# Another written-out order for the softmax's units in a four-layer block on one core

## The chip, the cores and the metric

The kernel runs on one core of a Trainium2 chip. The metric is the time of one execution on the device, in microseconds (us); lower is better. A core has a matrix engine (TensorE, PE in the profile; its weight loads are PEld), a vector engine (VectorE, DVE), a scalar engine (ScalarE, ACT), GpSimd (POOL) and a sync engine that issues DMAs (SyncE, SP). Each engine executes its own instructions in the order in which they are written, and waits where an instruction needs what another engine has not finished.

## The reference

The input x is 2 x 1024 x 512, in f32 throughout. Four layers follow each other, each on a layer norm of x and added to x:

```
x = x + attn_a(layernorm(x))   # 4 heads of 128: causal sigmoid(4 * scores), no softmax
x = x + ffn(layernorm(x))      # routing = softmax(x @ gate.T) over 8 experts
                               # out = (x * (routing @ in_scale)) @ sign(W).T * (routing @ out_scale) + bias
x = x + attn_b(layernorm(x))   # 32 heads of 16, one key and value head for all; below
x = x + ffn(layernorm(x))      # the same weights again

def attn_b(h):                 # this is the "softmax" of the text
    qkv = h @ Wqkv
    scores = einsum("bqhd,bkd->bhqk", q, k) * 16 ** -0.5
    scores = where(causal, scores + slope[head] * (pos_k - pos_q), -1e30)
    return einsum("bhqk,bkd->bqhd", softmax(scores), v) @ Wo
```

## The kernel before, in words

The two batches run one after the other. x of a batch lies in SBUF as eight tiles of 128 rows. Layers work on halves of four tiles (`c` = 0, 1). `l` numbers the norms: 0 before attention a, 1 before the first FFN, 2 before attention b, 3 before the second FFN.

**One order for all engines.** `plan()` (L56) writes one list of events. Each engine walks through this list and takes from it what concerns it, so the list is the order of every engine's queue. A *unit* is a piece of work whose matmuls go to a PSUM buffer which then one engine empties: `who` says which, "act" or "dve". A *step* has no such buffer.

**The rings.** Nearly all units use the ring "pair": three PSUM buffers of 128 x 1024, given out in turn. Before its matmuls, a unit waits on TensorE until the unit three places earlier in the ring has been emptied (`room`, L886). Units of the kinds mt, ot, tt and wo share one further buffer (`single`), and aux[0] takes the sums over the keys.

**The softmax of attention b** works on eight blocks of 128 queries (`qt`). Keys reach up to the causal limit, so block qt has qt + 1 key blocks. For each block:

- `max` (letter M below): scores of 128 queries against up to 512 keys for two heads or more, with a mask added by two more matmuls on the diagonal; VectorE reduces them to a row maximum (L1335), 1024 elements per partition in most. Blocks 0 to 7 have 4, 8, 16, 16, 20, 24, 32 and 32 of them.
- `mt` (T): the maxima of 32 heads are transposed (L1072), VectorE splits them in two parts (L1347), and SP writes them by four small DMAs (L673) into rows of the query stack `qs`. The scores of this block's exps then come out with the maximum subtracted. The first exp of a block waits for these DMAs (L1078).
- `exp` (E): scores of 128 keys against 128 queries of 8 heads (L1082), ScalarE takes the exponential into one of six buffers `pb` (L881). A block has 4 (qt + 1) of them. From the seventh on, an exp waits for the `pv` that read its buffer before.
- `pv` (V): exps times values for two exps, eight matmul records, into aux[0] (L931). 2 (qt + 1) per block.
- behind the last `pv` of each half of the heads: ScalarE copies aux[0] (L796), `ot` transposes it (L1098), VectorE divides (L1354, L1359); after both halves `tt` transposes back (L1103), ScalarE copies (L869), and `wo` multiplies by the output weights (L1108), after which VectorE adds to x (L1364). These three are the letter S: ot, ot, tt, wo for each block.

`qs` has three places for pairs of blocks. Stacks 2 and 3 are moved into it during the softmax, behind the `mt` of blocks 1 (THIRD_BEHIND) and 4 (MOVE_BEHIND), by 28 DMAs each on SP's queue (L613 to L632). Maxima of blocks 4 and 6 wait for them (L1044).

**The order before** comes from `softmax_events`. For each step of a key block it lays down exp, max, pv, exp, max (GROUP_ORDER), with one more max behind if there is one, and `pv` two groups late (LAG). Maxima are placed backwards from the exp that needs them, at most three per group (MAX_RATE), four groups ahead (LEAD). mt, ot, tt and wo come one to three `pv` late (`put_off`). What has no room ahead of the first group (`first`: 19 maxima and the mt of blocks 0 and 1) comes before all exps.

**The FFN behind** (layer 4) begins inside the softmax for its first half: `tail` in `plan` is a list of steps, norm, turn (transposes of the normed x), gate, logits, soft, stats, rT, two ins, four outs, and for the next batch its first norm, turn and qT. From the 53rd `pv` of 72 on, one of them follows each `pv` (TAIL_AT). A norm is: bn_stats on VectorE (L1239), aggregation, a power on POOL (L722), subtract and multiply on VectorE (L1202); for norms 1 and 3 POOL then adds the bias to x (L728).

**Between the batches** the second half of the last FFN of batch 0 is mixed with attention a of batch 1: `sig` (scores and sigmoid, two key blocks per unit), `weigh` (times values), `va` (values, on POOL). In batch 1 the norm of the FFN's first half (1, 0) stands ahead of the norm of attention a's second half (0, 1). The FFN's outs are stored by SP (L662), and the next batch's x is loaded into the same tiles behind (L665).

Of the kernel before, what the change touches and what calls it, by code (L numbers as in the profile page):

```python
# [28 lines left out]
E = 8  # L29
# [15 lines left out]
LEAD = 4  # L45
MAX_RATE = 3
THIRD_BEHIND = 1
MOVE_BEHIND = 4
TAIL_AT = 52
KEYS_AT = 3  # L50
GROUP_ORDER = ("exp", "max", "pv", "exp", "max")
LAG = 2
# [3 lines left out]
def plan():  # L56
# [78 lines left out]
    for b in range(B):  # L135
        if b == 0:
            attn_a(b, 2, 3)
            step("va", b, 1)
            attn_a(b, 3, HA)
        else:  # L140
            step("weigh", b, 2)
            step("weigh", b, 3)
            norm(b, 1, 0)
            turn(b, 1, 0)
            norm(b, 0, 1)
# [49 lines left out]
        first, rest = softmax_events()  # L195

# [15 lines left out]
        for e in first:  # L212
            softmax(e)

# [7 lines left out]
        if b + 1 < B:  # L222
            tail += [lambda: None, lambda: norm(b + 1, 0, 0), lambda: None,
                     lambda: turn(b + 1, 0, 0), lambda: step("qT", b + 1, 0)]
        group = 0
        for e in rest:
            softmax(e)
            if e[0] == "pv":
                group += 1
                if group > TAIL_AT and tail:  # L230
                    tail.pop(0)()
            if e == ("unit", "ot", NT - 1, 1) and b + 1 < B:
                assert not tail
                step("va", b + 1, 0)
                attn_a(b + 1, 0, 1)
# [3 lines left out]
        if b + 1 < B:  # L239
            attn_a(b + 1, 1, 2)  # L240
        turn(b, 3, 1)
        unit("act", "gate", b, 1, 1)
        if b + 1 < B:
            sigs(b + 1, 2)
        unit("dve", "logits", b, 1, 1)
        step("soft", b, 1, 1)
        if b + 1 < B:
            step("weigh", b + 1, 1)
        unit("act", "rT", b, 1, 1)
        unit("dve", "ins", b, 1, 1, 0)  # L250
        unit("dve", "ins", b, 1, 1, 1)
        if b + 1 < B:
            unit("act", "sig", b + 1, 3, 0)
        outs(b, 1, *range(TPC, NT))
        if b + 1 < B:
            unit("act", "sig", b + 1, 3, 2)
# [12 lines left out]
def softmax_events():  # L269

    groups = [(qt, half, kt) for qt in range(NT) for half in range(2) for kt in range(qt + 1)]
    extra = [[] for _ in groups]
    at, room_left = len(groups), 0
    first = []
    for qt in reversed(range(NT)):
        start = qt * (qt + 1) - LEAD  # L280
        if at > start:
            at, room_left = start, MAX_RATE
        us = [("mt", qt)] + [("max", qt, c, g) for c in reversed(range(qt // TPC + 1))
                             for g in reversed(range(0, G, packed(qt, c)))]
        for u in us:
            if room_left == 0:
                at, room_left = at - 1, MAX_RATE
            (extra[at] if at >= 0 else first).insert(0, ("unit",) + u)
            if u[0] == "max":
                room_left -= 1  # L290
    ev = []
    waiting = []
    for n, (qt, half, kt) in enumerate(groups):
        ahead = extra[n]
        waiting.append((qt, half, kt))
        exps = [("unit", "exp", qt, half, kt, gp) for gp in range(2)]
        for what in GROUP_ORDER:
            if what == "exp":
                ev.append(exps.pop(0))
            elif what == "max" and ahead:  # L300
                ev.append(turned_later(ahead.pop(0)))
            elif what == "pv" and len(waiting) > LAG:
# [11 lines left out]
def turned_later(u):  # L314

    return ("late", 1, u) if u[1] == "mt" else u
# [1094 lines left out]
```

## Time and profile before

| | |
|---|---|
| median of 3 runs | 1020.7 us (1019.08 to 1022.06) |
| the profiled execution | 1028.76 us, span 1027.0 us from the first to the last instruction |
| busy share of the span | TensorE 86%, VectorE 59%, ScalarE 45%, POOL 11% |
| mean granted clock of TensorE | 0.953 of full |
| largest groups | exps on ScalarE 287.4 us (288), maxima on VectorE 244.2 us (216, 1181 ns each) and 93.9 us (88, 1122 ns each), `pv` on TensorE 153.9 us, `max` 144.2 us, exps 135.4 us |
| chain that ended last | TensorE 63%, VectorE 12%, ScalarE 11%, issue 9% |

A busy time is the union of an engine's intervals. Matmuls are pipelined, so TensorE's busy time contains the time in which a result still runs out while the next matmul has begun. "Idle before" is the time in which an engine had nothing running ahead of such an instruction; what stands behind the arrow ended it. The softmax of batch 0 lies between 174 and 493 us, that of batch 1 between 676 and 989 us.

### The profile page before, as it was taken

What the parts mean: (1) busy time and instruction counts of PE and PEld (TensorE: products, weight loads), DVE (VectorE), ACT (ScalarE), POOL (GpSimd) and SP (SyncE); (2) the same over time, 40 slices, a digit from 0 to 9 for tenths busy, and PEclk for the clock granted to TensorE, in tenths of its full rate; (3) what the DMA queues carried; (4) which work ended last, traced back from release to release, by engine and by line L of the source; (5) the groups of instructions that cost most, each with busy time, mean ns of one, the idle gap of its engine ahead of it and who ended that gap; (6) DMA issues with size and microseconds to landing.
All of it is one profiled execution on the core that took longest, in us unless ns stands there. A gap on an engine that the chain in (4) does not pass through costs nothing.

```text
span 1027.0 us, 13786 instructions
## 1 busy us (share of the span) xinstructions
PE 881.4 (86%) x5535; PEld 466.6 (45%) x5535; DVE 602.4 (59%) x886; ACT 457.2 (45%) x556; POOL 116.5 (11%) x166
## 2 busy tenths in 40 slices
PE   4989988788988889898877999879899889889966
PEld 3767654433433333344555675444333433333434
DVE  5533563867778778434461354567777786883214
ACT  2443231145555564766423423204455456557712
POOL 5322201000000000201323102110000000001020
PEclk9999999799999999998988999987999999999966
DMA  9000046230050000011020000635002200000101
GB/s 253 2 1 1 1 69 96 36 52 2 3 83 2 1 3 1 3 41 42 1 82 1 1 1 10 106 51 82 5 2 42 43 3 2 1 3 1 41 1 41
DMA packets 36729, 31.00 MB, mean 30 GB/s; under 512 B 9765, under 2 KB 31281, under 8 KB 36602
## 3 DMA queue, kind: packets, MB, share of 16 engines
q1 hardware_dynamic: 36624, 30.10, 14.9%
q8 instruction: 44, 0.72, 0.3%
q14 instruction: 19, 0.16, 0.0%
q10 hardware_dynamic: 42, 0.02, 0.0%
HBM read 8.61 MB, written 4.19 MB: 12 GB/s over the span
## 4 chain that ended last, share of the span: by engine, by line
PE 63%; DVE 12%; ACT 11%; issue 9%; POOL 3%; DMA 1%; ACTq 0%; SPq 0%; DVEq 0%; POOLq 0%
PE aux L931 12%; PE pair L1082 9%; ACT pb L881 8%; PE aux L1108 6%; PE pair L978 6%; PE aux L917 5%; PE pair L1016 5%; PE pair L1049 5%; DVE nmx L1335 3%; PE pair L969 3%; PE pair L1024 3%; DVE st L1239 2%; PE aux L1098 2%; DVE mx L1335 1%; POOL x L728 1%
## 5 line engine op out<-in xcount | busy, mean ns | idle before, releaser
L881 ACT ACTIVATE pb<-pair 128x1024 f32<-128x1024 f32 x288 | 287.4, 1026 | 234.6 <-PE pair L1082 138.5
L1335 DVE TENSOR_REDUCE mx<-pair 128x2 f32<-128x1024 f32 (+3 forms) x216 | 244.2, 1181 | 35.5 <-PE pair L1049 24.3
L1082 PE MATMUL pair<-qs,kst_all 64*128 64x512 f32 x576 | 135.4, 488 | 38.6 <-ACT pb L881 38.5
L931 PE MATMUL aux<-pb,vb 128*32 128x512 f32 x1152 | 153.9, 606 | 1.4 <-ACT xnT L796 1.4
L1049 PE MATMUL pair<-kst_all,qs 64*128 64x512 f32 (+3 forms) x768 | 144.2, 421 | 9.2 <-DVE nmx L1335 4.7
L1082 PEld LDWEIGHTS pair<-qs,kst_all 64*128 64x128 f32 x576 | 52.3, 186 | 135.9 <-ACT pb L881 78.6
L1335 DVE TENSOR_REDUCE nmx<-pair 128x2 f32<-128x768 f32 (+3 forms) x88 | 93.9, 1122 | 11.4 <-PE pair L1060 10.9
L722 POOL TENSOR_TENSOR rstd<-ve,neghalf 128x4 f32<-128x4 f32 x16 | 16.4, 1028 | 690.3 <-DVE ve L1189 690.3
L1049 PEld LDWEIGHTS pair<-kst_all,qs 64*128 64x128 f32 x768 | 71.9, 197 | 40.8 <-DVE mx L1335 19.5
L978 PE MATMUL pair<-work,xnT 128*128 128x512 f32 (+1 forms) x192 | 74.3, 530 | 4.5 <-DVE work L1248 4.2
L1016 PE MATMUL pair<-wT,h_split 128*128 128x512 f32 x256 | 69.3, 414 | 1.1 <-ACT h_split L844 1.1
L917 PE MATMUL aux<-work 128*128 128x128 f32 x576 | 66.8, 276 | 1.1 <-POOL work L748 1.1
L917 PEld LDWEIGHTS aux<-work 128*128 128x128 f32 x576 | 65.5, 192 | 1.8 <-ACT work L825 1.3
L969 PE MATMUL pair<-ident,xn 128*128 128x128 f32 x256 | 42.5, 337 | 25.3 <-DVE xn L1202 25.3
L1108 PE MATMUL aux<-wo,xnT 128*128 128x512 f32 x128 | 62.0, 629 | 1.8 <-ACT xnT L869 1.8
L807 ACT ACTIVATE xnT<-pair 128x1024 f32<-128x1024 f32 x28 | 27.8, 1022 | 79.0 <-PE pair L969 79.0
L1024 PE MATMUL pair<-xnT,wqkv 128*128 128x512 f32 x128 | 57.4, 599 | 4.9 <-ACT xnT L807 4.9
L1016 PEld LDWEIGHTS pair<-wT,h_split 128*128 128x128 f32 x256 | 47.0, 194 | 17.9 <-issue 7.8
L978 PEld LDWEIGHTS pair<-work,xnT 128*128 128x128 f32 x192 | 37.2, 205 | 36.0 <-issue 24.5
L969 PEld LDWEIGHTS pair<-ident,xn 128*128 128x128 f32 x256 | 38.4, 177 | 31.6 <-issue 31.1
L1364 DVE TENSOR_TENSOR x<-aux,x 128x512 f32<-128x512 f32 x16 | 11.1, 692 | 65.6 <-PE aux L1108 65.6
L1056 PE MATMUL pair<-after_q,place 64*128 64x128 bf16 (+2 forms) x352 | 48.8, 270 | 0.0
(149 smaller groups left out, 894.4 us busy)
## 6 DMA issues: line engine op xcount, KB each, us to landing
qs<-qT_hi SPq DMA_DIRECT2D x128, 64.0 KB, 2.4
x<-in_L_attn_a_x_dram SPq DMA_DIRECT2D x8, 512.0 KB, 4.7
qs<-narrow SPq DMA_DIRECT2D x32, 128.0 KB, 4.4
qs<-q_early SPq DMA_DIRECT2D x32, 64.0 KB, 2.4
qs<-h_split SPq DMA_DIRECT2D x32, 64.0 KB, 2.4
out_dram<-xn SPq DMA_DIRECT2D x4, 512.0 KB, 3.0
out_dram<-work SPq DMA_DIRECT2D x4, 512.0 KB, 2.9
signs<-in_L_ffn_weight_dram SPq DMA_DIRECT2D x1, 1024.0 KB, 7.6
```

Source lines behind the costliest of these rows:

```text
L881: eng.activation(pb[:, n % NPB, :, :], bank[:, :, :], ACT.Exp).then_inc(act_took, 1)
L917: mm = eng.matmul(aux[n % 2][:, lo:lo + P], aw[m % 2][:, i, lo:lo + P], va[:, i, h * P:(h + 1) * P], start=(i == 0), stop=(i == t))
L931: mm = eng.matmul(aux[0][j * QR:(j + 1) * QR, :], vb[:, kt, :], pb[:, exp_index[u["k"]] % NPB, i, :], start=(kt == 0), stop=(kt == qt), ti ...
L969: mm = eng.transpose(bank[:, kt // 2, at:at + P], xn[:, t, kt * P:(kt + 1) * P], ident[:, :])
L978: mm = eng.matmul(bank[:, i - i0, w:CH], xnT[:, h, i * P:(i + 1) * P], qT[:, h, c * CH + w:(c + 1) * CH], start=True, stop=True)
L1016: mm = eng.matmul(bank[:, 0, :], h[:, kt, t % TPC * P:(t % TPC + 1) * P], wT[:, kt, :], start=(h is h_hi and kt == 0), stop=(h is h_lo and ...
L1024: mm = eng.matmul(bank[:, 0, :], wqkv[:, kt, k * P:(k + 1) * P], xnT[:, kt, c * CH:(c + 1) * CH], start=(kt == 0), stop=(kt == KT - 1))
L1049: mm = eng.matmul(bank[:, i, a * w:(a + 1) * w], qs[mine, qt // 2 % NQS, g + a, qt % 2 * P:(qt % 2 + 1) * P], kst[qt // 2][mine, c * CH:c ...
L1056: eng.matmul(last[i][:, :, w - P:w], lower[mine, :], after_q[mine, :].unsqueeze(1).to_broadcast([HP, n, P]), start=False, stop=False, skip ...
L1082: mm = eng.matmul(bank[:, i, :], kst[qt // 2][mine, kt * P:(kt + 1) * P], qs[mine, qt // 2 % NQS, g:g + GQ, qt % 2 * P:(qt % 2 + 1) * P], ...
L1108: mm = eng.matmul(bank[:, 0, :], attT[:, kt * P:(kt + 1) * P], wo[:, kt, :], start=(kt == 0), stop=(kt == KT - 1))
L1335: eng.tensor_reduce(o, bank[:, :, 0:n * w].rearrange("p j (a w) -> p j a w", a=n), AX.X, ALU.max, negate=True).then_inc(dve_took, 1)
```

## The change

The generator of the order, with its constants, goes. In its place stand eight strings of letters, one letter for one unit or step; each letter takes the next of its kind (E, M, T, V, S as above, X the next step of the FFN behind). The same units exist as before: 144 E, 152 M, 8 T, 72 V and 32 S per batch. There are 15 X: the same steps up to outs, and the next batch's norm. The first X stands among the exps of block 5 (the sixth), the last ahead of the last three `pv`.

The next batch's turn and qT leave this list: the turn's two units stand behind the last ot and the last tt, and the sigs of attention a, which began behind the last ot, begin behind `wo`. In the mix that follows, weigh 0 and 1 and the sigs stand later. In batch 1 the norm (0, 1) with va now comes ahead of the FFN's norm (1, 0), as in batch 0. On SP the load of the next x is issued ahead of the store.

```diff
-LEAD = 4
-MAX_RATE = 3
+SOFTMAX_ORDER = (
+    "MMMMTMMMMEMMEMMEETMMMVMMMV",
+    "MEMMEMMMMVMEMMMEMSEEVTMEMSEMMVEMEMSMMMSMEMV",
+    "MMSEVMEMSEEMMSEMVEETMVMEMVMEMVMMMSEMMSEV",
+    "MEMVEMEMEMMEMVMEMVEMESEMEVTMEMVEMSMEMVMEMVMEV",
+    "MMMSEMESMVEMESMEMVEMSEMEMEMVEMVMMMSEMEVETMMVEMVEMESEMEMEMVEMEVMEMV",
+    "MMEVMEMSEMEXVEEEVEVEEMVMEMMEMMMEVMEMSMMXTMEVMMMSEEMVSEMEVMEMVMEXMEVEMEV",
+    "MEXSEMEVMEVMEEVEMVMEEVMEMSMEMVMEMVXMMESEMEVEMEVMEXEVEMXMEMVEMVEEETXXVV",
+    "SEEXXEXESVEEXEEVVEEEVXEESVEEEVEEVVEEESVEEESVEEVEEVEVEEXEVVVSSS",
+)
-TAIL_AT = 52
-GROUP_ORDER = ("exp", "max", "pv", "exp", "max")
-LAG = 2
...
         else:
+            for t in range(TPC, NT):
+                step("stats", b, 0, t)
             step("weigh", b, 2)
+            norm(b, 0, 1, 0)
+            step("va", b, 1)
             step("weigh", b, 3)
-            norm(b, 1, 0)
-            turn(b, 1, 0)
-            norm(b, 0, 1)
         turn(b, 0, 1)
...
-        if b == 0:
-            norm(b, 1, 0)
-        else:
-            step("va", b, 1)
+        norm(b, 1, 0)
         attn_a(b, HA + 1, HA + 2)
-        if b == 0:
-            turn(b, 1, 0)
+        turn(b, 1, 0)
...
         if b + 1 < B:
-            tail += [lambda: None, lambda: norm(b + 1, 0, 0), lambda: None,
-                     lambda: turn(b + 1, 0, 0), lambda: step("qT", b + 1, 0)]
-        group = 0
-        for e in rest:
+            tail.append(lambda: norm(b + 1, 0, 0))
+        for e in softmax_events():
+            if e[0] == "behind":
+                if tail:
+                    tail.pop(0)()
+                continue
             softmax(e)
-            if e[0] == "pv":
-                group += 1
-                if group > TAIL_AT and tail:
-                    tail.pop(0)()
-            if e == ("unit", "ot", NT - 1, 1) and b + 1 < B:
+            if b + 1 < B and e == ("unit", "ot", NT - 1, 1):
                 assert not tail
+                unit("act", "turn", b + 1, 0, 0)
+            if b + 1 < B and e == ("unit", "tt", NT - 1):
+                unit("act", "turn", b + 1, 0, 2)
+                step("qT", b + 1, 0)
                 step("va", b + 1, 0)
-                attn_a(b + 1, 0, 1)
...
+    steps = [(qt, half, kt) for qt in range(NT) for half in range(2) for kt in range(qt + 1)]
+    nexts = {
+        "E": [("unit", "exp") + g + (gp,) for g in steps for gp in range(2)],
+        "M": [("unit", "max", qt, c, g) for qt in range(NT) for c in range(qt // TPC + 1)
+              for g in range(0, G, packed(qt, c))],
+        "T": [("unit", "mt", qt) for qt in range(NT)],
+        "V": [("pv",) + g for g in steps],
+        "S": [("unit",) + u for qt in range(NT) for u in (("ot", qt, 0), ("ot", qt, 1), ("tt", qt), ("wo", qt))],
+    }
+    ev = [("behind",) if what == "X" else nexts[what].pop(0) for what in "".join(SOFTMAX_ORDER)]
...
                     eng.wait_ge(xf_added, tile_index(b, 1, t + 1) + 1)
+                    if b + 1 < B:
+                        eng.dma_start(x[:, t:t + 2, :], xv[b + 1, :, t:t + 2, :]).then_inc(x_loaded[t // 2], 16)
                     eng.dma_start(ov[b, :, t:t + 2, :], osb[1][t // TPC][:, t % TPC:t % TPC + 2, :]
                                   ).then_inc(stored[t // 2], 16)
-                    if b + 1 < B:
-                        eng.dma_start(x[:, t:t + 2, :], xv[b + 1, :, t:t + 2, :]).then_inc(x_loaded[t // 2], 16)
```

## Rows read from the trace of the kernel before

**Rows 1.** Stretches: us, busy us of PE, PEld, DVE, ACT, POOL; granted clock, DMA.
```profile
222.00:424.00 202.00, 178.02 (x1301) 73.77 (x1301) 153.55 (x174) 109.20 (x116) 2.40 (x3) 1.00 0.07 12
424.00:473.00 49.00, 46.25 (x287) 19.53 (x284) 16.11 (x30) 36.36 (x45) 3.62 (x3) 1.00 0.14 44
926.00:975.00 49.00, 46.25 (x288) 19.55 (x284) 14.87 (x27) 36.36 (x45) 3.65 (x3) 1.00 0.06 22
724.00:926.00 202.00, 177.90 (x1301) 73.76 (x1301) 153.57 (x174) 109.18 (x116) 2.37 (x3) 1.00 0.08 12
```
**Rows 2.** Waits from 222 to 424: who for whom, us in total, times, longest.
```profile
DVE x L1364 <- PE aux L1108: 19.5, 6, 3.5
...
PE pair L1082 <- ACT pb L881: 16.8, 37, 0.7
...
DVE mx L1335 <- PE pair L1049: 12.2, 15, 4.6
```
**Rows 3.** Timeline of TensorE, 405 to 424: start us, us, instructions [idle before].
```profile
408.21 0.50 PE L1082 MATMUL pair<-qs,kst_all 64*128 64x512 f32 x2
408.55 0.40 PE L1049 MATMUL pair<-kst_all,qs 64*128 64x512 f32 x2
...
410.37 0.49 PE L1049 MATMUL pair<-kst_all,qs 64*128 64x512 f32 x2
...
410.89 1.06 PE L931 MATMUL aux<-pb,vb 128*32 128x512 f32 x8
...
411.89 0.50 PE L1082 MATMUL pair<-qs,kst_all 64*128 64x512 f32 x2
...
421.25 1.98 PE L969 MATMUL pair<-ident,xn 128*128 128x128 f32 x16 [1.81 <-DVE xn L1202]
```
**Rows 4.** Timeline around block 5's `wo`: TensorE, then VectorE's addition.
```profile
385.38 3.70 PE L1108 MATMUL aux<-wo,xnT 128*128 128x512 f32 x8
389.01 0.50 PE L1082 MATMUL pair<-qs,kst_all 64*128 64x512 f32 x2
...
389.12 0.69 DVE L1364 TENSOR_TENSOR x<-aux,x 128x512 f32<-128x512 f32 x1 [2.96 <-PE aux L1108]
```
**Rows 5.** Groups of the FFN's steps, whole span: xcount | busy us, mean ns | idle before.
```profile
L1006 PE MATMUL pair<-narrow 64*128 64x256 f32 x64 | 11.5, 313 | 3.2 <-ACT narrow L836 3.2
L992 PE MATMUL pair<-fold,xn 128*128 128x8 f32 x64 | 8.7, 263 | 0.8 <-ACT xn L833 0.8
L985 PE MATMUL pair<-xnT,gateT 128*32 128x512 f32 x48 | 7.2, 674 | 4.9 <-ACT xnT L807 4.9
...
L1291 DVE TENSOR_TENSOR xn<-pair,xnT 128x1024 f32<-128x1024 f32 x4 | 4.9, 1224 | 5.4 <-PE pair L1006 5.4
```
**Rows 6.** Timeline of the softmax's start, batch 0: TensorE and SP's queue.
```profile
192.13 0.27 PE L1072 MATMUL aux<-ident,nmx 128*32 128x128 f32 x1 [2.80 <-DVE nmx L1335]
...
196.42 3.65 SPq L622 DMA_DIRECT2D qs<-narrow  x4
...
219.80 0.59 SPq L673 DMA_DIRECT2D qs<-mT_lo  x1
...
222.02 0.50 PE L1082 MATMUL pair<-qs,kst_all 64*128 64x512 f32 x2 [0.37 <-ACT pb L881]
```
**Rows 7.** Timeline of batch 0's tail: VectorE's stats and TensorE's turn for batch 1.
```profile
472.95 1.29 DVE L1239 BATCH_NORM_STATS2 st<-x 128x6 f32<-128x512 f32 x2 [3.71 <-DMA x<-in_L_attn_a_x_dram]
...
476.65 3.65 PE L969 MATMUL pair<-ident,xn 128*128 128x128 f32 x16 [3.58 <-DVE xn L1202]
```
**Rows 8.** Timeline between the batches: VectorE, POOL, TensorE.
```profile
529.00 2.47 DVE L1239 BATCH_NORM_STATS2 st<-x 128x6 f32<-128x512 f32 x4
...
540.06 1.01 POOL L722 TENSOR_TENSOR rstd<-ve,neghalf 128x4 f32<-128x4 f32 x1
541.80 3.65 PE L969 MATMUL pair<-ident,xn 128*128 128x128 f32 x16 [4.36 <-DVE xn L1202]
...
547.18 13.31 PE L978 MATMUL pair<-work,xnT 128*128 128x512 f32 x32 [1.73 <-DVE work L1248]
```

More of the change, by code:

```diff
@@ L193, in plan @@
         unit("act", "v", b, 0)
-        first, rest = softmax_events()
         def softmax(e):
@@ L211, in plan @@
         unit("act", "v", b, 1)
-        for e in first:
-            softmax(e)
         tail = [lambda: norm(b, 3, 0), lambda: turn(b, 3, 0), lambda: unit("act", "gate", b, 1, 0),
@@ L239, in plan @@
         if b + 1 < B:
-            attn_a(b + 1, 1, 2)
+            sigs(b + 1, 0)
         turn(b, 3, 1)
+        if b + 1 < B:
+            unit("act", "sig", b + 1, 1, 0)
         unit("act", "gate", b, 1, 1)
         if b + 1 < B:
-            sigs(b + 1, 2)
+            step("weigh", b + 1, 0)
         unit("dve", "logits", b, 1, 1)
@@ L247, in plan @@
         if b + 1 < B:
-            step("weigh", b + 1, 1)
+            unit("act", "sig", b + 1, 1, 2)
+            unit("act", "sig", b + 1, 2, 0)
         unit("act", "rT", b, 1, 1)
+        if b + 1 < B:
+            unit("act", "sig", b + 1, 2, 2)
         unit("dve", "ins", b, 1, 1, 0)
         unit("dve", "ins", b, 1, 1, 1)
-        if b + 1 < B:
-            unit("act", "sig", b + 1, 3, 0)
         outs(b, 1, *range(TPC, NT))
         if b + 1 < B:
-            unit("act", "sig", b + 1, 3, 2)
+            step("weigh", b + 1, 1)
+            sigs(b + 1, 3)
     return units, events
@@ L269, in softmax_events @@
 def softmax_events():
[L275 to L302, printed above, removed]
-                q2, h2, k2 = waiting.pop(0)
-                ev.append(("pv", q2, h2, k2))
-                ev += after(q2, h2, k2)
-        ev += [turned_later(u) for u in ahead]
@@ L307, in softmax_events @@
-    for q2, h2, k2 in waiting:
-        ev.append(("pv", q2, h2, k2))
-        ev += after(q2, h2, k2)
-    return first, put_off(ev)
-def turned_later(u):
-    return ("late", 1, u) if u[1] == "mt" else u
-def after(qt, half, kt):
-    if kt < qt:
-        return []
-    return [("late", 1, ("unit", "ot", qt, half))] + ([("late", 2, ("unit", "tt", qt)), ("late", 3, ("unit", "wo", qt))] if half == 1 else [])
-def put_off(ev):
-    out, late = [], []
-    for e in ev:
-        if e[0] == "late":
-            late.append([e[1], e[2]])
-            continue
-        out.append(e)
-        if e[0] == "pv":
-            for x in late:
-                x[0] -= 1
-            out += [x[1] for x in late if x[0] <= 0]
-            late = [x for x in late if x[0] > 0]
-    return out + [x[1] for x in late]
+    steps = [(qt, half, kt) for qt in range(NT) for half in range(2) for kt in range(qt + 1)]
@@ L341, in build @@
+    assert not any(nexts.values())
+    return ev
 def build(nc, x_in, bv_q, bv_k, bv_v, wqkv_in, wo_in, w_in, bias_in, gate_in, ics_in, ocs_in, cq_in, ramp_in, out):
@@ L661, in _ @@
                     eng.wait_ge(xf_added, tile_index(b, 1, t + 1) + 1)
+                    if b + 1 < B:
+                        eng.dma_start(x[:, t:t + 2, :], xv[b + 1, :, t:t + 2, :]).then_inc(x_loaded[t // 2], 16)
                     eng.dma_start(ov[b, :, t:t + 2, :], osb[1][t // TPC][:, t % TPC:t % TPC + 2, :]
                                   ).then_inc(stored[t // 2], 16)
-                    if b + 1 < B:
-                        eng.dma_start(x[:, t:t + 2, :], xv[b + 1, :, t:t + 2, :]).then_inc(x_loaded[t // 2], 16)
                 elif e[0] == "unit" and e[1]["kind"] == "mt":
```

## The prediction, made before the result was known

> **What bounds the kernel now.** I read the busy table by stretches first, then the waits inside its longest stretch, then the timeline of single steps there. Each batch spends most of its time in the softmax stage. In batch 0, the 202 us from the first exp of query block 2 to the first exp of block 7 hold 178.0 us of TensorE's busy time, 153.6 of VectorE's and 109.2 of ScalarE's; batch 1 repeats this to the tenth [rows 1]. No engine is full: VectorE idles 48.4 us. Behind it, from 424 to 473, no row maxima are left: TensorE is 94% busy and VectorE 33%. The waits name the holes of the long stretch: VectorE sits 19.5 us before the six additions of the output projection (`wo`), 12.2 us before maxima that TensorE has not issued, and TensorE 16.8 us at the head of its queue for a bank that an exp still occupies [rows 2]. TensorE executes in order and the three pair banks are handed out in order, so the written order decides who starves.
>
> TensorE's own steps, start to start, are 0.34 us for an exp unit, 0.52 for a maximum before a `pv` and 1.00 for a `pv` [rows 3]; between two maxima I take 0.35, so 0.42 on average. `wo` takes 3.63 from its start to the next unit's [rows 4].
>
> **The change in the long stretch.** I counted the letters of both orders between the exps of block 2 and block 7: 100 exps in each, 117 maxima before and 118 after, 50 and 51 `pv`, six `wo` and eleven `ot` each, and 2 against 9 of the FFN's steps. So the work stays; the seven extra FFN steps come in (gate, logits, soft, one stats, rT, two ins). On TensorE gate, logits and ins are 1.2 + 1.1 + 1.4 = 3.7 us busy by their groups [rows 5], rT's four transposes an estimated 0.5 (a quarter of the turn's 1.98, [rows 3]); some of that is pipelined, I take 3.5. TensorE's steps: 51 pv x 1.00 + 100 exps x 0.34 + 118 maxima x 0.42 + 6 wo x 3.63 + 17 transposed units x 0.58 + diagonals, T and the FFN's turn 9 + 3.5 = 179 us (173 before, 86% of 202; the 0.58 and the 9 are estimates from the same timeline). VectorE gains 7 us: four passes of 1.22 [rows 5], a stats and the routing's short ones: 160.6.
>
> Two routes to the new length. By VectorE: before, `wo` came after one exp, one max and a pv, so VectorE ran dry for 3 us each time (2.96 in [rows 4]; 19.5 / 6 = 3.25). Now five of six come behind MM or MMM (E in between for the sixth): three maxima are 3.5 us of reduces that start 0.54 after the first's issue, while `wo` ends 1.2 + 3.63 us after it, which leaves about 0.8 us. That frees 6 x 2.45 = 14.7 us. The long runs of exps without maxima behind each T are broken up or carry FFN work; I count half of the 12.2 us [rows 2]. 160.6 + 48.4 - 14.7 - 6 = 188. By TensorE: 179 us of steps at 86% would be 208, at the 94% of the stretch from 424 [rows 1] 190; at 90% 199. I take the middle of 188 and 199, 193.6: **-8.4 us per batch, -17**. The bounds: 208 (+6 each) if the new order is no denser than the old, 182 (-20 each) if TensorE is nearly never idle.
>
> By the Trainium skill's "Perfetto Trace Analysis", section "Identifying the Most-Contended Engine", TensorE's busy share does not tell how near it is to its limit, and its weight loads should be read instead. These are 73.8 us of 202 [rows 1], 37%, which would make VectorE the bound, and the sum would end at VectorE's 160.6 us (rival d). The trace bears the rule out halfway: busy shares do overlap here, but the steps above are taken start to start and have no overlap left in them, and they still fill 86%.
>
> **The start of the stage.** Exps now begin after 8 maxima instead of 19. That saves little, because SP's queue holds a chain: block 1's maxima are transposed at 192.13, behind them SP issues 28 DMAs of a query stack (from 196.42), then block 2's maxima (last issue 219.80), and block 2's first exp stood at 222.02 [rows 6]. This chain of 29.9 us stays in the new order. The transposition moves back a little, since four exps and a wait for block 0's rows now come ahead. Up to that exp the old order issues 35 maxima, the new one 34, so nothing is gained on the way. **+1.5 us per batch, +3.** The same kind of issue run hangs behind block 4's T (some 26 us to its last landing); 19 maxima, 14 exps and 6 pv now come before block 6's first maximum needs it, some 28 us of steps: hidden, at worst 2 us open.
>
> **Behind block 7's first exp.** The tail loses gate, logits, rT and ins (3.5 us of TensorE) and two `pv` (2.0). That stretch is 94% TensorE in both batches [rows 1], so this counts in full: -5.5 in each batch. In batch 0 it also loses the wait for the next batch's x: VectorE's stats stood 3.71 us for the load, TensorE 3.58 us, and the turn then ran 3.65 us in the stream [rows 7], against 1.98 for the same sixteen transposes elsewhere [rows 3]. Now twenty exps and nine `pv` lie between the steps that free x and the norm, so the load is hidden behind them, and the turn goes into the gaps of the last ot, tt, wo chain, where a sig unit was: -7.2. **Together -18.** If the gaps don't take the turn, 2 us come back. Of the two DMAs that change places on SP, the x load gains the issue time of one. The stores still come after the last T, so no row of maxima queues behind them on SP; the norm's rstd and bias additions meet a POOL that is busy for 2.4 us in the long stretch [rows 1].
>
> **Between the batches.** The norm of the second half for attention used to stand behind the FFN's norm: POOL added the bias first and gave its rstd at 540.06, TensorE turned from 541.80 and began the next scores at 547.18 [rows 8]. In the new order stats start when x's last tiles land (VectorE read them at 529.00 [rows 8]). With them, aggregation, POOL's 1.0 and the norm, the turn begins near 534, the scores near 539.5: -7.7. The FFN's turn (2 us) and about 1 us of sig units move behind, so **-5**; bounds 0 and -10. The first loads of weights, the first half of batch 0 and the last 38 us of the kernel stay as they are.
>
> **Sum.** +3 - 17 - 18 - 5 = -37. The profiled execution took 1028.8 us (span 1027.0), so the same one would take 992. The median of the runs before is 1020.7, 8 us less; I take the difference over: **984 us**.
>
> **Rivals.**
> (a) Denser than I think: TensorE at 98% of its steps, 182 us per long stretch: another -23, 961. For it: the tail reaches 94% with only ScalarE beside it. Against: every T and `ot` stalls an in-order queue.
> (b) No denser: the holes move, the long stretch stays at 86%, 208 us. Then +12 + 3 - 18 - 5 = -8, 1013. For it: three banks and two orders that are both served strictly in turn; TensorE's 16.8 us of waits for an exp's bank [rows 2] would only change their place.
> (c) Slower: runs of maxima hold TensorE. The new stretch has ten runs of three to five maxima (only exps and maxima counted), the old none above two. With full banks each maximum beyond the second waits for a reduce (1.18, against a step of 0.42): 15 x 0.76 = 11 us per batch; and behind each of the ten runs ScalarE has run dry and waits for an exp's 0.50 us of matmuls [rows 3] and a little more, an estimated 6 us together. If that lies on TensorE's path and `wo` gives nothing back, the stretch is 202 + 17: +34 + 3 - 18 - 5 = +14, 1035. It turns from gain to loss where the long stretch passes 212 us, 84% of TensorE's steps. Against: most of these runs end in `wo` or a `pv`, in which VectorE empties them.
> (d) VectorE alone bounds, and its queue closes up: 160.6 us [rows 1, 5], -41 per batch instead of -8.4, 919. Against: TensorE's 179 us of steps would have to fit into 160. The page of the Trainium skill cited above would have it so.
>
> **Chances.** Forecast 0.53 (968 to 1003), (a) 0.20, (b) 0.15, (c) 0.10, (d) 0.02. Range 957 to 1014: below lie (d) and a quarter of (a), above (c) and a little of (b), 0.2 in all. A measurement of this kernel tells some 0.3%, 3 us, from no change; by that, faster 0.84 (forecast, a, d and most of b), within 0.06 (the edges of b and c), slower 0.10.
>
> **What would show it.** Right: VectorE's wait before the `wo` additions down from 3.25 to about 1 us each; the stretch from block 2's to block 7's first exp at 185 to 200 us with seven more FFN steps in it; no wait of VectorE for x in batch 0's tail; batch 1's turn of the second half some 8 us nearer to the last out. Wrong: that stretch above 212 us, TensorE waiting at maxima for VectorE's reduces in sum above 15 us per batch, block 2's first exp more than 4 us later after block 1's T, or TensorE's clock below full in 222 to 424.

## The result, and the profile after

The changed kernel takes 950.1 us (median of 4 runs, 946.2 to 960.3) against 1020.2: ratio 0.931, 95% interval 0.927 to 0.935. Faster was right; the size was not: -70 us where -37 was forecast, 7 us below the range. The profiled execution took 960.31 us (span 958.6), the longest of the four.

The stages of the two profiled executions, cut at events of the timeline (batch 0 / batch 1; us):

| stage | before | after | difference | forecast |
|---|---|---|---|---|
| first maximum reduced to block 2's first exp | 45.1 / 45.2 | 43.2 / 44.9 | -1.9 / -0.3 | +1.5 / +1.5 |
| to block 7's first exp ("the long stretch") | 201.6 / 201.6 | 184.9 / 184.2 | -16.7 / -17.4 | -8.4 / -8.4 |
| to the last `wo` addition ("the tail") | 69.2 / 62.9 | 49.8 / 50.9 | -19.4 / -12.0 | -12.7 / -5.5 |
| batch 0's last `wo` addition to batch 1's first maximum | 186.0 | 187.0 | +1.0 | -5 |
| batch 1's last `wo` addition to the end | 38.5 | 36.8 | -1.7 | 0 |

The stretches that answer to [rows 1] (us, busy us of PE, PEld, DVE, ACT, POOL, granted clock, DMA share, GB/s), and one between the batches:

```profile
220.00:405.00 185.00, 182.33 (x1347) 78.34 (x1347) 157.81 (x184) 113.29 (x124) 6.00 (x5) 0.97 0.08 13
405.00:443.00 38.00, 38.00 (x232) 16.48 (x234) 13.86 (x30) 30.36 (x37) 1.02 (x1) 1.00 0.19 56
687.00:871.00 184.00, 181.16 (x1347) 77.79 (x1347) 158.02 (x184) 113.42 (x124) 5.99 (x5) 0.98 0.08 13
455.00:510.00 55.00, 43.77 (x211) 32.52 (x210) 25.63 (x52) 18.05 (x31) 15.34 (x26) 0.84 0.12 39
```

TensorE idled 24.0 us in the long stretch before (202 - 178.0); now 2.7 (185 - 182.3), with the FFN's early steps in it. In the tail it went from 94% busy to no gap at all in the 38 us from 405. VectorE's idle time fell from 48.4 to 27.2 us. The waits of the long stretch, for [rows 2] (who for whom: us, times, longest):

```profile
PEld pair L997 <- DVE mx L1283: 15.8, 27, 0.8
...
DVE x L1312 <- PE aux L1056: 6.8, 6, 3.5
...
DVE mx L1283 <- PE pair L997: 6.1, 14, 0.9
...
PE pair L1030 <- DMA qs<-mT_lo: 5.6, 2, 5.0
...
PE pair L997 <- DVE mx L1283: 0.6, 2, 0.3
```

The additions behind `wo` (L1312) wait 1.1 us each, not 3.25. TensorE's 37 waits of 16.8 us for an exp's bank have no row any more. The first row is TensorE's weight loads (PEld), which run ahead; the matmuls (PE) themselves wait 0.6 us at maxima for VectorE (the last row). The one long wait of PE, 5.0 us for a DMA, ends at 220.02, where the long stretch begins; it counts in the stage ahead of it.

That start, for [rows 6] (start us, us, instructions, idle before):

```profile
192.43 0.27 PE L1020 MATMUL aux<-ident,nmx 128*32 128x128 f32 x1 [0.39 <-DVE nmx L1283]
...
195.80 3.65 SPq L570 DMA_DIRECT2D qs<-narrow  x4
...
218.04 0.59 SPq L621 DMA_DIRECT2D qs<-mT_lo  x1
220.02 0.80 PE L1030 MATMUL pair<-qs,kst_all 64*128 64x512 f32 x2 [5.01 <-DMA qs<-mT_lo]
```

SP's chain is the old one: 27.6 us from block 1's transposition to block 2's first exp, 29.9 before; TensorE now stands in front of it for 5 us. Behind this wait the granted clock is 0.50 from 220 to 230 us and 1.00 from 230 to 260; the 0.97 of the long stretch comes from there.

Between the batches, for [rows 7, 8]:

```profile
460.37 4.94 POOL L676 TENSOR_TENSOR x<-x,bias_bc 128x512 f32<-128x512 f32 x4 [2.20 <-DVE xn L1150]
...
465.26 1.52 POOL L696 TENSOR_SCALAR_AFFINE_SELECT work<-work 128x128 f32<-128x128 f32 x6
...
466.40 4.61 PE L865 MATMUL aux<-work 128*128 128x128 f32 x20 [2.92 <-issue]
...
481.15 3.25 PE L964 MATMUL pair<-wT,h_split 128*128 128x512 f32 x8 [1.70 <-ACT h_split L792]
...
491.92 2.08 PE L964 MATMUL pair<-wT,h_split 128*128 128x512 f32 x8
...
504.39 1.98 PE L917 MATMUL pair<-ident,xn 128*128 128x128 f32 x16 [1.53 <-DVE xn L1150]
```

Batch 1's turn of the second half (504.39) now begins 10.4 us after the end of TensorE's last out, 18.7 before: the 8 us forecast. In this execution they are spent again: the first `weigh` stands 2.92 us, POOL having done the bias ahead of the masks, and TensorE's granted clock is low behind it (one out takes 3.25 us, later 2.08; 0.84 over the 55 us). Another run shows that the low clock does not always follow this wait (last section).

### The profile page after: what moved, and what is told of

It is laid out like the page before. It is cut to its first block, busy times and chain, and to the rows that moved or that the text cites. A ratio compares the mean times of both kernels' runs of the same rounds, so it can differ in the third digit from the quotient of the medians.

```text
span 958.6 us, 13786 instructions
## 1 busy us (share of the span) xinstructions
PE 864.5 (90%) x5535; PEld 464.2 (48%) x5535; DVE 601.0 (63%) x886; ACT 454.0 (47%) x556; POOL 116.8 (12%) x166
## 4 chain that ended last, share of the span: by engine, by line
PE 65%; DVE 16%; issue 8%; ACT 4%; SPq 3%; POOL 2%; DMA 2%; ACTq 0%; DVEq 0%; POOLq 0%
PE aux L879 12%; PE pair L1030 8%; PE pair L997 7%; PE pair L926 6%; PE aux L1056 6%; PE pair L964 5%; DVE nmx L1283 5%; PE aux L865 5%; DVE mx L1283 3%; PE pair L972 3%; PE pair L917 3%; DVE st L1187 2%; SPq L578 2%; DVE xn L1150 1%; ACT pb L829 1%
## 5 line engine op out<-in xcount | busy, mean ns | idle before, releaser
L829 ACT ACTIVATE pb<-pair 128x1024 f32<-128x1024 f32 x288 | 283.6, 1030 | 198.8 <-PE pair L1030 133.0
L879 PE MATMUL aux<-pb,vb 128*32 128x512 f32 x1152 | 151.9, 604 | 0.0
L1030 PE MATMUL pair<-qs,kst_all 64*128 64x512 f32 x576 | 127.9, 468 | 13.9 <-DMA qs<-mT_lo 11.3
L1030 PEld LDWEIGHTS pair<-qs,kst_all 64*128 64x128 f32 x576 | 52.1, 187 | 90.3 <-DVE mx L1283 29.9
L964 PE MATMUL pair<-wT,h_split 128*128 128x512 f32 x256 | 72.1, 426 | 2.9 <-ACT h_split L792 2.8
L865 PE MATMUL aux<-work 128*128 128x128 f32 x576 | 68.8, 281 | 2.9 <-issue 2.9
L865 PEld LDWEIGHTS aux<-work 128*128 128x128 f32 x576 | 67.6, 197 | 4.3 <-issue 3.8
L1056 PE MATMUL aux<-wo,xnT 128*128 128x512 f32 x128 | 62.9, 637 | 0.9 <-ACT xnT L817 0.9
L964 PEld LDWEIGHTS pair<-wT,h_split 128*128 128x128 f32 x256 | 48.4, 200 | 21.4 <-issue 8.4
L917 PE MATMUL pair<-ident,xn 128*128 128x128 f32 x256 | 37.2, 307 | 11.9 <-DVE xn L1150 11.9
L1150 DVE TENSOR_SCALAR xn<-x,mv,rstd 128x512 f32<-128x512 f32 x64 | 30.7, 544 | 22.3 <-POOL rstd L670 22.3
L879 PEld LDWEIGHTS aux<-pb,vb 128*32 128x32 f32 x1152 | 23.9, 108 | 42.4 <-issue 34.0
```

Source lines behind the costliest of these rows:

```text
L829: eng.activation(pb[:, n % NPB, :, :], bank[:, :, :], ACT.Exp).then_inc(act_took, 1)
L865: mm = eng.matmul(aux[n % 2][:, lo:lo + P], aw[m % 2][:, i, lo:lo + P], va[:, i, h * P:(h + 1) * P], start=(i == 0), stop=(i == t))
L879: mm = eng.matmul(aux[0][j * QR:(j + 1) * QR, :], vb[:, kt, :], pb[:, exp_index[u["k"]] % NPB, i, :], start=(kt == 0), stop=(kt == qt), ti ...
L917: mm = eng.transpose(bank[:, kt // 2, at:at + P], xn[:, t, kt * P:(kt + 1) * P], ident[:, :])
L964: mm = eng.matmul(bank[:, 0, :], h[:, kt, t % TPC * P:(t % TPC + 1) * P], wT[:, kt, :], start=(h is h_hi and kt == 0), stop=(h is h_lo and ...
L1030: mm = eng.matmul(bank[:, i, :], kst[qt // 2][mine, kt * P:(kt + 1) * P], qs[mine, qt // 2 % NQS, g:g + GQ, qt % 2 * P:(qt % 2 + 1) * P], ...
```

## The experiments

All are medians with the ratio to the kernel before, run beside it on the same chip; differences in us below are differences of these ratios, times 1020. Names with b_ edit the old order, with x_ the new one. "Stretch" and "tail" are the stages above, batch 0 / 1.

| run | us | ratio [95%] | stretch | tail |
|---|---|---|---|---|
| b_wo | 1016.7 | 0.993 [0.991, 0.995] | 198.0 / 198.0 | 68.9 / 59.7 |
| b_ffn | 1035.9 | 1.012 [1.008, 1.016] | 215.7 / 215.8 | 59.6 / 56.2 |
| b_both | 1023.4 | 1.001 [0.998, 1.003] | 209.2 / 209.1 | 59.6 / 56.2 |
| x_wo_back | 991.8 | 0.970 [0.964, 0.975] | 208.6 / 206.2 | 49.7 / 49.5 |
| x_ffn_late | 980.6 | 0.961 [0.959, 0.964] | 190.6 / 186.6 | 60.8 / 58.6 |
| x_max_half | 939.2 | 0.922 [0.919, 0.925] | 182.4 / 182.7 | 49.8 / 49.5 |
| b_max_half | 999.8 | 0.980 [0.979, 0.981] | 197.3 / 196.8 | 69.7 / 64.4 |
| x_wo_half | 940.0 | 0.919 [0.915, 0.923] | 179.2 / 181.3 | 46.8 / 46.1 |
| x_open_old | 965.6 | 0.944 [0.938, 0.951] | 184.9 / 184.6 | 49.8 / 51.2 |
| x_bias_late | 950.0 | 0.930 [0.922, 0.937] | 184.3 / 185.5 | 49.8 / 49.5 |
| x_start_old | 946.6 | 0.927 [0.919, 0.936] | 182.4 / 181.2 | 49.8 / 51.2 |
| x_third2 | 950.0 | 0.931 [0.924, 0.938] | 189.3 / 192.0 | 49.8 / 49.4 |
| b_alt | 1055.2 | 1.033 [1.029, 1.037] | 215.9 / 215.8 | 69.8 / 63.0 |
| b_alt_wo | 1043.3 | 1.022 [1.017, 1.027] | 210.0 / 210.0 | 70.6 / 64.4 |
| b_alt_all | 1037.9 | 1.016 [1.011, 1.020] | 214.0 / 214.0 | 59.6 / 57.9 |
| b_group | 1025.9 | 1.004 [1.001, 1.007] | 204.5 / 202.8 | 67.3 / 58.8 |
| b_apart | 1010.8 | 0.988 [0.983, 0.993] | 195.8 / 195.9 | 70.9 / 59.4 |
| b_apart_ffn | 1017.2 | 0.996 [0.993, 0.998] | 205.1 / 205.1 | 58.9 / 57.3 |

**One part of the change put into the old order.** The theories here: the gain is that of `wo`'s new place (projection), or that of exps and maxima in turn (alternation). b_wo moves `wo`, b_ffn the FFN's steps, b_both both.

```
b_wo    - return first, put_off(ev)
        + return first, wo_behind(put_off(ev))    # wo of blocks 0-5 waits for two more maxima
b_ffn   - if group > TAIL_AT and tail: ...        # one FFN step per pv from the 53rd on
        + BEHIND_AT = (31, 36, 40, 42, 49, 51, 52, 54, 54, 56, 56, 56, 57, 60, 67, ...)
        + for _ in range(BEHIND_AT.count(group)): ...
```

> The order before, with one thing of the new one: the output projections of blocks 0 to 5 come after the next two maxima instead of right behind a pv. Theory 'projection' (the gain comes from VectorE having maxima to reduce while TensorE multiplies by the output weights): VectorE's dry time before each of 12 additions falls from 3.25 to about 1.5 us, 20 us less: 1000. Theory 'alternation' (the gain comes from how exps and maxima follow each other all along, so that TensorE finds an emptied bank each time): at most 5 us less, 1015, since the 16.8 us of waits for an exp's bank stay.

> The order before, with only the FFN's steps at the places (counted in pv) where the new order has them, from the sixth block on. Theory 'FFN early' (these steps fill holes of the long stretch and shorten the tail behind block 7's first exp): 6.5 us of TensorE leave each tail and cost nothing earlier, 13 less: 1007. Theory 'alternation': what leaves the tail lengthens the long stretch, 0 to -4: 1018.

> The order before with both: projections after two maxima and FFN steps early. If these two make up the change, it comes near the new kernel's long stretch and tail, about 970. Sum of the two theories' own effects: 987. 'Alternation': 1010 to 1015.

`wo` alone gives 7 us, 3.6 in each stretch, near "alternation". The early FFN alone costs 13 us, and together they cancel; b_ffn and b_both are slower than any theory had them. Neither is the gain. In b_ffn the FFN's norm stands in VectorE's queue ahead of maxima, and TensorE stops for it (timeline, batch 0):

```profile
332.87 2.46 DVE L1240 BATCH_NORM_STATS2 st<-x 128x6 f32<-128x512 f32 x4
...
337.11 1.92 DVE L1203 TENSOR_SCALAR xn<-x,mv,rstd 128x512 f32<-128x512 f32 x4 [1.30 <-POOL rstd L723]
...
339.57 3.48 DVE L1336 TENSOR_REDUCE mx<-pair 128x2 f32<-128x1024 f32 x3
...
340.84 0.80 PE L1050 MATMUL pair<-kst_all,qs 64*128 64x512 f32 x2 [5.97 <-DVE mx L1336]
```

From 332.87 VectorE does no maximum for 6.7 us; TensorE stands for 5.97 of them and finds a lower clock behind it, as the next window says (us, busy us by engine, clock, DMA, GB/s):

```profile
342.00:382.00 40.00, 36.80 (x279) 15.77 (x271) 20.63 (x26) 22.60 (x25) 2.11 (x2) 0.90 0.01 2
```

In the new order only two maxima are issued between the start of the same norm and 334.67, where VectorE takes up maxima again; TensorE goes on with exps and `pv` (timeline, batch 0):

```profile
328.59 2.46 DVE L1187 BATCH_NORM_STATS2 st<-x 128x6 f32<-128x512 f32 x4
...
332.33 0.50 PE L1030 MATMUL pair<-qs,kst_all 64*128 64x512 f32 x2
...
332.83 1.92 DVE L1150 TENSOR_SCALAR xn<-x,mv,rstd 128x512 f32<-128x512 f32 x4 [1.30 <-POOL rstd L670]
...
333.62 1.06 PE L879 MATMUL aux<-pb,vb 128*32 128x512 f32 x8
...
334.67 3.54 DVE L1283 TENSOR_REDUCE mx<-pair 128x2 f32<-128x768 f32 x4
```

**One part taken out of the new order.** x_wo_back puts each `wo` of the long stretch back behind a `pv`; x_ffn_late puts all FFN steps behind block 7's T.

```
x_wo_back   - "...EMEMSMMMSMEMV"      x_ffn_late  - "...EVMEMVMEXMEVEMEV", "MEXSEMEV..."  (all X)
            + "...EMEMSMMMMEMVS"                  + "...TVXVX", "SEEEESVXEEEEVXVXEEEVX..."
```

> The new order with the projections of blocks 0 to 5 put back right behind a pv (five in front of the run of maxima that hid them, that of block 0 behind the next pv). 'Projection': VectorE runs dry for 2.3 us more at ten to twelve of them, +23: 973. 'Alternation': +6 at most, 956.

> The new order with the FFN's steps taken out of blocks 5 and 6 and put behind block 7's T, one per pv as the old order had them (the next batch's norm stays last). 'FFN early': the tail takes back gate, logits, rT and ins and TensorE's waits there, +10 per batch, and the long stretch gives back 3.5: +13, 963. 'TensorE is busy all the time in both places': it doesn't matter where the steps stand, +3 at most: 953.

Each costs far more than it brings in the old order: 39 and 31 us. x_wo_back does not move `wo` alone: without it the maxima that it stood among follow each other directly. VectorE's wait for `wo` is back, and now TensorE pays for it (waits of VectorE and of TensorE):

```profile
DVE x L1312 <- PE aux L1056: 21.5, 6, 5.0
...
PE pair L1030 <- DVE mx L1283: 7.6, 8, 1.8
...
PE pair L997 <- DVE mx L1283: 4.3, 9, 0.6
```

The same stretch of that run as a window, columns as in [rows 1]:

```profile
216.00:425.00 209.00, 194.67 (x1347) 81.31 (x1349) 157.90 (x184) 114.18 (x124) 5.98 (x5) 0.92 0.07 12
```

TensorE idles 14.3 us, 11.6 more than in the new order, and its records are 12.3 us longer at a clock of 0.92 instead of 0.97: half of what `wo` costs there comes with the clock. x_ffn_late shows what the early steps are for: the tail is 11.0 and 7.7 us longer, and the long stretch, with five ring units of the FFN fewer, is not shorter but 5.7 and 2.4 us longer (TensorE stands there 2.8 us for the FFN's norm and 2.0 us ahead of a T, in each batch). So in the new order the FFN's early steps cost the stretch next to nothing.

**Which engine is full now.** x_max_half and b_max_half reduce half of each maximum's columns (exps scaled by 0.01); x_wo_half leaves out half of `wo`'s matmuls.

```
x_max_half, b_max_half  - ... rearrange("p j (a w) -> p j a w", a=n), AX.X
                        + ... rearrange("p j (a w) -> p j a w", a=n)[:, :, :, 0:w // 2], AX.X
x_wo_half               - for kt in range(KT): mm = eng.matmul(...)
                        + for kt in range(KT // 2): mm = eng.matmul(...)
```

> The new order, in which each maximum is reduced over half of its columns only (and exps are taken of a hundredth of the score, so that they stay finite), which takes about 0.5 us off each of 304 reduces. 'TensorE bounds the long stretch now' (its idle time there is 2.7 of 185 us): the stretch stays at 180 to 185, the start of the stage gets shorter by some 10 us per batch: 925 to 940. 'VectorE bounds': the stretch falls by 25 us or more: under 890.

> The old order with the same half reduces. If TensorE's 24 us of idle time in the long stretch came from VectorE, the stretch falls from 202 to about 180 and the kernel to 955. If it came from exps' banks and the projections, whose waits ScalarE ends, the stretch loses at most 8 us: 985 with the shorter start.

> The new order with half of the matmuls of each output projection (two of four key tiles left out), 1.8 us of TensorE less at each of 16. 'TensorE bounds': all of it comes off, 29 us: 921. 'VectorE bounds, the projections are hidden behind reduces': only those four without maxima beside them count, 7 us: 943.

In x_max_half VectorE has a third less to do, and the long stretch ends 2 us sooner, full of TensorE (window):

```profile
219.00:401.00 182.00, 178.09 (x1345) 76.79 (x1345) 101.15 (x184) 112.78 (x124) 5.99 (x5) 0.98 0.08 14
```

So VectorE doesn't bound the new order's long stretch; TensorE, busy all through it, does. In the old one the same cut brought 4.5 us per batch there and 8 at the stage's start. The opposite test came out at less than half of what "TensorE bounds" expected: taking out 24 of 48 `wo` records shortens the stretch by 5.7 and 2.9 us, the kernel by 12 us where 29 was expected and 7 if VectorE bounded. In x_wo_half TensorE is busy 9.1 us less, but idles 5.8 us, and its matmuls wait 3.1 us for reduces in place of 0.6 (window and waits of PE):

```profile
221.00:400.00 179.00, 173.21 (x1323) 73.43 (x1322) 157.45 (x184) 113.81 (x124) 5.98 (x5) 0.98 0.09 14
PE pair L997 <- DVE mx L1283: 2.3, 6, 0.6
PE pair L1030 <- DVE mx L1283: 0.8, 2, 0.5
```

So TensorE bounds, with VectorE close behind it: what comes off TensorE is won only in part.

**The other parts of the diff.** x_open_old has the old opening of batch 1, x_bias_late POOL's bias behind the masks, x_start_old the old start (12 maxima and both T ahead of the first exp), x_third2 moves stack 2 behind block 2's T.

```
x_open_old   - stats of tiles 4-7; weigh 2; norm(b, 0, 1, 0); va 1; weigh 3
             + weigh 2; weigh 3; norm(b, 1, 0); turn(b, 1, 0); norm(b, 0, 1)
x_bias_late  - if l in (1, 3): <bias>    + the same, for l = 3, c = 1 of batch 0 after the first ins
x_start_old  - "MMMMTMMMMEMMEMMEETMMMVMMMV"      + "MMMMTMMMMMMMMTMEMEMMVMEMEV"
x_third2     - THIRD_BEHIND = 1                  + THIRD_BEHIND = 2
```

> The new order with the old opening of batch 1 (the FFN's first norm and turn ahead of the norm of attention a's second half, va one head later). My forecast's step: the second half's turn falls back behind POOL's bias additions, +8 us, less 2 for the turn that is then earlier: 956. Rival: the way from the last wo of batch 0 to the first maximum of batch 1 took 186 us before and 187 after, so this change brings nothing: 950.

> The new order, in which POOL adds the bias for the last half of batch 0's FFN behind the masks of batch 1's first three heads instead of ahead of them. If the masks' place in POOL's queue is what TensorE waited 2.9 us for after the last wo, and its half clock from there to the outs followed from that idle time, the outs end 6 to 9 us earlier: 943. Rival: the routing's chain bounds that stretch anyway: 949 to 950.

> The new order with the old start: twelve maxima and both T before the first exp. If block 2's first exp hangs on SP's chain of DMAs behind block 1's T, as I forecast, nothing is lost: 948 to 952. If starting exps early is part of the gain: +4 to +8 per batch, 958 to 966.

> The new order with the third query stack moved behind block 2's T instead of block 1's. Block 2's first exp waited 5.0 and 5.6 us for the maxima's DMAs, which stand behind that stack's 28 DMAs on SP. If this wait costs: it goes, and block 4's first maximum, some 13 us of steps later, waits for the stack instead: -2 to -5 per batch, 940 to 946, or no change, 950, if the two waits are of the same size. If the stack then comes later than that: +5 per batch, 960.

In the new order the new opening is worth 13 us, twice what was expected (x_open_old: 195.7 between the batches at a clock of 0.83 behind the last `wo`; 187.0 at 0.84 with the new opening). The bias ahead of the masks costs nothing in the median. The seven other x_ runs, with the new opening, took 176.5 to 186.5 us between the batches, the profiled execution 187.0 and the kernel before 186.0. The early exps at the start bring nothing: in x_start_old TensorE stands 0.6 us instead of 5 for the DMA in front of the long stretch, the stretch's clock is 0.99, and it is 2.5 and 3.0 us shorter. x_third2 takes 5 and 7 us out of the start and puts 4 and 8 into the long stretch: the DMA wait only moves.

**What in the order closes TensorE's gaps?** Theory A was the exps' bank. In the old order's group E M V E M M the next group's exp takes the bank of the last one, three places before it.

```
b_alt      - ev += [turned_later(u) for u in ahead]
           + every other group's third maximum is held for the end of the next group
b_alt_wo   + besides, wo behind the next run of three maxima        b_alt_all  + besides, BEHIND_AT
b_group    - GROUP_ORDER = ("exp", "max", "pv", "exp", "max")
           + GROUP_ORDER = ("exp", "max", "exp", "max", "pv")
```

> The old order, in which the last of three maxima of every other group is put off to the end of the next group; wo and the FFN's steps stay where the old order has them. In the long stretch of a batch 10 in place of 38 pairs of successive exps then lie exactly three ring places apart, so that the later one needs the very bank that the earlier one's exp still reads. Theory A (that shared bank is what costs: 37 waits of TensorE for ScalarE, 16.8 us per batch): the waits fall to some 10 with 4 to 5 us, the long stretch from 202 to about 190 us in both batches, time about 997 us. Theory B (the bank waits only mark where TensorE has run ahead of the other engines, and the gain needs the holes to be filled with wo and FFN too): stretch 198 to 202, time 1012 to 1022 us.

> As the old order with the put-off maximum, and besides it each wo of blocks 0 to 5 moved behind the next run of three maxima. Theory A: stretch about 186 us (the wo waits of 19.5 us on VectorE fall to about 7 too), time about 990 us. Theory B, on which the order of exps and the place of wo count only together: clearly below both of them alone (wo alone gave 1017), about 985 to 1000 us. A time within 5 us of the order with the put-off maximum alone would say that wo's place is worth nothing there either.

> As the one before, and besides it the FFN's steps at the counts of pv at which the new order has them, from the sixth block on. Theory A, in which the tail is paid for by holes that exist once exps no longer wait: the tail shortens by 9 and 4 us as it did with early FFN steps alone, the long stretch stays below 193 us, time about 965 to 980 us. Rival: the FFN's steps cost the long stretch what they cost it in the old order, 14 us per batch, and the time is no lower than without them, 985 us or more.

> The old order with each group's pv behind its second exp and second maximum in place of ahead of them: the ring's order of banks is the same (38 pairs of exps three places apart), but TensorE has a pv of about 0.7 us to do between the second exp and the next group's first, ahead of most of the 37 waits. Theory A: the waits fall from 16.8 to under 6 us per batch; if the wait itself is the loss, the long stretch falls by 8 to 11 us, time about 1000 us. Theory B: the waits move to maxima or to pv, and stretch and time stay within 4 us of before.

Theory A falls, and with the wrong sign. In b_alt exps hardly wait for each other any more, but the maxima, now in runs of three, wait for the exp before them (waits of PE), and TensorE idles 31.9 us of 216 (222 to 438; clock 0.97) where it idled 24.0 of 202:

```profile
PE pair L1050 <- ACT pb L882: 15.0, 30, 0.7
PE pair L1050 <- DVE mx L1336: 6.2, 12, 0.6
PE pair L1083 <- ACT pb L882: 3.9, 7, 0.7
```

On top of b_alt, `wo`'s new place brings 11 us and the early FFN some 6 more, the latter within the noise; both runs stay slower than the old order. b_group changes what is waited for, not how long, as theory B had it (waits of PE):

```profile
PE pair L1082 <- DVE mx L1335: 21.0, 30, 1.0
```

Theory C was cover: steps that take no bank of the ring (`ot`, `tt`, `wo`, T, `pv`) give the reader of a bank its time, and the old order lays them side by side.

```
b_apart      - return first, put_off(ev)
             + return first, apart(put_off(ev))   # each mt, ot, tt, wo held until 3 ring units
                                                  # after the last pv or such step, or the next pv
b_apart_ffn  + besides, BEHIND_AT
```

> The old order with nothing moved but the steps that don't take a bank of the ring of three (the turn of maxima mT, the attention output's turns ot and tt, and wo): each of them, which the old order issues right behind a pv, waits until three units of the ring have been issued since the last pv or such step, and at the latest until the next pv. Exps, maxima and pv keep their order. Theory C (cover): a unit of the ring waits for the reader of the unit three places before it, unless TensorE has a step outside the ring between the two; by the written order 74 of the 219 ring units of the long stretch have none between, here 40, in the order with the early FFN 26 of 225. The stretches of before and after give (201.6 - 184.9) / (74 - 26) = 0.35 us for each, so 34 fewer are 12 us: stretch about 190 us in both batches, time about 997 us (992 to 1004). Rival D (only the whole written-out order gains, as with the single parts so far): stretch 198 us or more, time 1012 us or more.

> As the one before, and besides it the FFN's steps at the counts of pv at which the order with the early FFN has them. Theory C: 44 of 224 ring units without cover in the long stretch, about 191 us with the four units of the FFN that it takes in; the tails 9 and 4 us shorter, as early FFN steps alone made them; time about 984 us (976 to 994), so that the early FFN, which cost 15 us in the old order, now gains. Rival E: the FFN's steps cost the long stretch 14 us per batch again and the time is that of the one before, or over it by 10 us or more.

Half of it: 12 us, the best of the old order's variants that do the same work, and 5.8 per stretch for the 12 expected. The exps' wait for ScalarE's banks halves, 16.8 to 7.8 us (waits of PE in b_apart; then VectorE's wait for `wo` there and in b_wo):

```profile
PE pair L1101 <- ACT pb L900: 7.8, 18, 0.7
PE pair L1068 <- DVE mx L1354: 3.7, 6, 0.7
...
DVE x L1383 <- PE aux L1127: 12.1, 6, 3.0
...
DVE x L1379 <- PE aux L1123: 11.7, 6, 2.4
```

b_apart moves `wo` too, and VectorE waits for it about as long as in b_wo, where that alone gave 3.6 us per stretch. So cover is not shown apart from `wo`'s place: its own share of the 5.8 us may be as little as 2.2. The price of 0.35 us per uncovered unit falls with it: by the written orders x_wo_back has 44 of them and a stretch of 208.6, b_apart 40 and 195.8. And the early FFN still costs 9 us per stretch, TensorE again standing 5.7 us once at a maximum behind the FFN's norm.

## Why the prediction was right and wrong

**The start (+3)** was right in its cause: SP's chain of DMAs sets block 2's first exp, and it kept its length within 2.3 us. It came out at -2, and x_start_old shows that the exps drawn forward count for nothing. One sign of being wrong that the prediction named did come: a clock below full in the long stretch, 0.97. By x_start_old it is mostly the price of this start, TensorE's wait for the DMA, and not of the order behind it.

**The long stretch (-17, measured -34)** is the step that failed, and in it one term: "179 us of steps", "at 90% 199", and the middle of that and of VectorE's 188. Wrong was this second route, which had no reason of its own for 90%: the 179 us of steps fill 97% of 184.9, and TensorE's busy time is 182.3 of 185 us, 98.6%. This is rival (a), 182, named with a chance of 0.20; the reason against it, that every T and `ot` stalls the queue, did not hold, for the waits of PE in the new stretch have no row at a T or `ot`. The idle share of the old order was no measure of the new one's.

The VectorE route came out almost to the number: its idle time fell by 21.2 us (forecast 14.7 + 6 = 20.7), `wo`'s wait to 1.1 us each (about 0.8), VectorE's wait for maxima to half (12.2 to 6.1). These waits moved as forecast, but that their sum gives 188, near 185, is in part luck: x_max_half shows that VectorE's waits don't set the length. With a third less work VectorE idles 81 us in place of 27, and the stretch is 182.

**Rival (c)**, TensorE held by runs of maxima, did not occur here (0.6 us of PE's waits). Runs of maxima can hold TensorE: b_alt, with fourteen runs of three per stretch, is 34 us slower, but its maxima wait mostly for an exp's bank (15.0 us) and less for a reduce (6.2), so it is not quite the mechanism that (c) names. The new order's runs mostly have `wo`, T or a `pv` in or behind them; that this is why they cost nothing is not shown apart. **Rival (d)**, VectorE alone: the Trainium skill's "Perfetto Trace Analysis", section "Identifying the Most-Contended Engine", does not go by TensorE's matmul busy share, but by its matmul work against the peak and by its weight loads. The weight loads are now 78.3 of 185 us, 42%, and VectorE is busy 85%, so by this share the bound would be VectorE. The runs disagree: with VectorE's work cut by a third the stretch stays at 182 us.

**The tail (-18, measured -31)** was mis-sized in the same term. I left it at 94%; TensorE's busy time fell by 8.3 us (46.25 to 38.0; forecast 5.5 for batch 1), and its 2.75 us of gaps went too. Batch 0's extra gain, from the next x no longer waited for, was 7.4 us (7.2). x_ffn_late gives the FFN's share: 11.0 and 7.7 us.

**Between the batches (-5)**: the turn came 8.3 us nearer, as forecast. In the profiled execution the low clock took it back (+1.0); the seven runs above lie from -9.5 to +0.5, on average at -5. (The old order's runs in the table took 182.7 to 185.9 there, the profile before 186.0, so some 1 us of this is not the change's.)

**What the parts are worth, and what stays open.** Shown: neither `wo`'s place (-7), nor the early FFN (+13), nor both (0), nor exps apart (+34), nor steps outside the ring apart (-12) makes the gain of 70 in the old order, while the first two taken out of the new one cost 39 and 31. The traces point to why the FFN's sign turns: in the old order TensorE stops for 6 us at the maxima behind its norm, in the new one few maxima stand there and it goes on. No run moves the norm alone. The old order's variants end at 195.8 us per stretch; the last 11 us to 185 were reached by no single rule among these runs. Which units' places make them is open.

## What to carry to other kernels

Where engines share a ring of buffers in a fixed order, a part of a reordering has no price of its own: taking in the early FFN meant +13 us in one order and -31 in the other. In this case the better forecast was the engine with the most work at nearly its full time; the density of the old order told nothing of the new one's. Test a bound from both sides: here taking work off VectorE gave 2 us and taking 9 us off TensorE gave 3 to 6, so the two lie close together. Put long work of one engine where the other engines' next units don't need that engine.

## What the hardware showed beside

The longer stops of TensorE cost more than their length in these runs. Behind the wait of 5.97 us in b_ffn the granted clock of the next 40 us was 0.90, and the first record behind it is 0.80 us long instead of 0.50. So is the exp behind the DMA wait of 5.0 us at 220.02; the 10 us behind that wait ran at 0.50, TensorE's lower level of 1.2 GHz, and x_start_old, with a wait of 0.6 us there, kept 0.99 and a stretch 2.5 us shorter.

Of a shorter stop that can't be said. Behind 2.92 us between the batches the clock was 0.84 over 55 us in the new kernel's profile. x_wo_back has the same wait at the same place, and its clock stayed at 1.00; there `weigh` takes 2.47 us in place of 4.61, and the stage 176.5 in place of 187.0:

```profile
486.17 2.47 PE L865 MATMUL aux<-work 128*128 128x128 f32 x20 [2.92 <-issue]
...
475.00:530.00 55.00, 43.96 (x231) 30.64 (x230) 30.71 (x64) 22.42 (x38) 18.42 (x31) 1.00 0.11 39
```

What decides between the two wasn't tested. Where waits of 0.7 us lie apart, as before the change, the stretch kept 1.00 [rows 1].
